# One full 32-bit matmul per product instead of three float32r matmuls on split operands

## The chip, the cores and the metric

The kernel runs on one core of one Trainium2 chip. The time is the device time of one launch in microseconds (us). Of the kernel before three runs were timed, and one execution was recorded by the profiler. The engines are TensorE (PE, with its weight loads PEld), VectorE (DVE), ScalarE (ACT), GpSimd (POOL) and SyncE (SP).

## The reference

1024 tokens (4 x 256) with 256 features go through two gated blocks. The first normalises each token, picks one of four experts by its token id and applies a gated product with that expert's 256 x 256 matrix, used three times; the second normalises again and applies a base matrix plus the low-rank matrix (rank 16) of the one of eight experts that has the largest router logit.

```python
def reference(x, ids, ctx, g_xattn, g_ffn, W_base, b_base, router_W, A, Bw):
    h = layernorm(x)
    e = minimum(clip(ids, 0, 12499) // 3125, 3)            # expert of a token
    y = (silu(h @ ctx[e].T) * (h @ ctx[e].T)) @ ctx[e].T   # the same matrix as gate, up and down
    x = x + tanh(g_xattn[0]) * y
    h = layernorm(x)
    base   = h @ W_base.T + b_base
    expert = argmax(softmax(h @ router_W.T))               # one of 8
    low    = (h @ A.T) * onehot(expert)                    # 8 x 16 = 128 columns
    x = x + tanh(g_ffn[0]) * (base + 2 * low @ Bw.T)
    return x
```

All values are float32.

## The kernel before, in words

The tokens are sorted by expert into 8 tiles of 128 rows: the sort is done on the chip at the start (DVE and PE), POOL then gathers the rows tile by tile. As a tile may hold rows of two experts, three extra passes follow the main ones for the experts whose first row lies inside a tile; so the first block has 11 passes (`PASSES`): seven main, three extra, one main.

A pass of the first block: ACT centres the tile (`centre`), PE turns it by two 128 x 128 transposes (`turn_x`), the turned tile is copied out of PSUM, PE multiplies it with the expert's matrix (`first_product`), ACT takes the SiLU, DVE the product with it (`gate_h`), PE turns that (`turn_a`), it is copied out, PE multiplies again (`second_product`), DVE adds the result to the tile (`residual1`). A tile of the second block (FFN): PE turns it (`turn_x1`), the copy, one product with 392 columns (`ffn_product`: base, low-rank and router together), DVE takes the largest logit and masks the low-rank part, PE turns it (`turn_hm`), the copy, the low-rank product (`delta_product`), DVE adds (`residual2`), POOL stores. ACT takes the statistics of the second normalisation (`stats2`).

The matmuls run on float32r operands, which hold a value's rounded upper part. So every operand that PE has turned is kept twice: ACT copies the upper part (`..._hi`, `upper`, `x_upper`), rounded to float32r, and DVE writes what is left (`..._lo`, `lower`, `x_lower`) from PSUM minus that. Every product over one 128-row half is then three matmuls (`passes`): upper x upper, upper x rest, rest x upper. The context matrices are split in the same way at the start: the rest of two of them on DVE, of the other two by a matmul with a negated identity (`ctx_rest`) and a copy on ACT.

Each engine has one queue, written out by hand and worked through strictly in order; semaphores join them. The loop `for i in ITERATIONS` stands in PE's, ACT's and DVE's program. In iteration i PE issues `first_product(i)`, `turn_a(i-1)`, `second_product(i-2)`, a filler matmul with a register load (`load_expert`) and the next `turn_x`; ACT `silu_of(i)`, `centre`, `upper` of pass i-1; DVE `x_lower`, the mean (`aggregate`), `gate_h(i)`, `lower` of pass i-1, `residual1(i-2)`, then `measure` of a later tile. From iteration 12 on the FFN tiles follow in the same manner: `ffn_product(j-1)`, `turn_x1(j+1)`, `delta_product(j-3)`, `turn_hm(j-2)`. POOL's program ends with eight stores, each behind the result of its tile.

Of the kernel before, what the change touches and what calls it, by code (L numbers as in the profile page):

```python
# [25 lines left out]
P = 128  # L26
# [8 lines left out]
def build_block(nc, x, token_ids, ctx_w, g_xattn, g_ffn, w_base, b_base, router_w, lora_a, lora_b, out):  # L35
# [46 lines left out]
    with ExitStack() as stack:  # L82
# [11 lines left out]
        neg_ident = sb("neg_ident", [P, P], F32R)  # L94
# [43 lines left out]
        ctx_hi = sb("ctx_hi", [P, E, KC, D], F32R)  # L138
        ctx_lo = sb("ctx_lo", [P, E, KC, D], F32R)
# [3 lines left out]
        ffn_hi = sb("ffn_hi", [P, KC, FW], F32R)  # L143
        ffn_lo = sb("ffn_lo", [P, KC, FW], F32R)
        lora_b_nat = sb("lora_b_nat", [P, KC, GR])
        lora_b_ctr = sb("lora_b_ctr", [P, KC, GR])
        lora_b_hi = sb("lora_b_hi", [P, D], F32R)
        lora_b_lo = sb("lora_b_lo", [P, D], F32R)
# [8 lines left out]
        xT = sb("xT", [P, T + E - 1, 2, KC, P], F32R)  # L157
        silu = sb("silu", [P, 2, D])
        act = sb("act", [P, 2, D])
        aT_hi = sb("aT_hi", [P, 2, KC, P], F32R)  # L160
        aT_lo = sb("aT_lo", [P, 2, KC, P], F32R)
        x1T_hi = sb("x1T_hi", [P, 2, KC, P], F32R)
        x1T_lo = sb("x1T_lo", [P, 2, KC, P], F32R)
# [8 lines left out]
        hmT_hi = sb("hmT_hi", [P, 2, P], F32R)  # L172
        hmT_lo = sb("hmT_lo", [P, 2, P], F32R)
# [37 lines left out]
        neg_ident_done = sem("neg_ident_done")  # L211
# [16 lines left out]
        ctx_hi_done = sem("ctx_hi_done")  # L228
        ctx_lo_dve = sem("ctx_lo_dve")
        ctx_rest_done = sem("ctx_rest_done")  # L230
        ctx_lo_done = sem("ctx_lo_done")
        ffn_turned = sem("ffn_turned")
        ffn_hi_done = sem("ffn_hi_done")
        ffn_lo_done = sem("ffn_lo_done")
        lora_b_turned = sem("lora_b_turned")
        lora_b_hi_done = sem("lora_b_hi_done")
        lora_b_lo_done = sem("lora_b_lo_done")
# [8 lines left out]
        xT_hi_done = sem("xT_hi_done")  # L246
        xT_lo_done = sem("xT_lo_done")
# [4 lines left out]
        aT_hi_done = sem("aT_hi_done")  # L252
        aT_lo_done = sem("aT_lo_done")
# [4 lines left out]
        x1T_hi_done = sem("x1T_hi_done")  # L258
        x1T_lo_done = sem("x1T_lo_done")
# [9 lines left out]
        hmT_hi_done = sem("hmT_hi_done")  # L269
        hmT_lo_done = sem("hmT_lo_done")  # L270
# [4 lines left out]

        def passes(hi, lo, w_hi, w_lo):

            return ((hi, w_hi), (hi, w_lo), (lo, w_hi))
# [134 lines left out]
        def _(sc):  # L413
# [8 lines left out]
            def ctx_lower(e):  # L422
                sc.wait_ge(ctx_rest_done, e - 1)
                sc.activation(ctx_lo[:, e].rearrange("p c n -> p (c n)"), ps_ctx[e][:], ACT.Copy).then_inc(ctx_lo_done, 1)

            sc.wait_ge(consts_pool, CONSTS)
            sc.activation(neg_ident[:], ident[:], ACT.Copy, scale=-1.0).then_inc(neg_ident_done, 1)
            sc.wait_ge(gates_in, 32)
            sc.activation(gates[:], gates_raw[:], ACT.Tanh).then_inc(gates_done, 1)
            ctx_upper(0)  # L430
            ctx_upper(1)
            ctx_upper(2)
            ctx_upper(3)
            ctx_lower(2)
            ctx_lower(3)


# [9 lines left out]
            def ffn_upper(k):  # L447
                sc.wait_ge(ffn_turned, k + 1)
                sc.activation(ffn_hi[:, k], ps_ffn[0][:, 0:FW], ACT.Copy).then_inc(ffn_hi_done, 1)

            def lora_b_upper():
                sc.wait_ge(lora_b_turned, 1)
                sc.activation(lora_b_hi[:], ps_ffn[0][:, 0:D], ACT.Copy).then_inc(lora_b_hi_done, 1)


            def extra_x(e):

                if e == 1:
                    sc.wait_ge(xT_lo_done, T)
                sc.activation(xT[:, T + e - 1].rearrange("p a c n -> p (a c n)"),  # L460
                              xT[:, bass.ds(extra_at[e - 1], 1)].rearrange("p t a c n -> p (t a c n)"),
                              ACT.Copy).then_inc(extra_x_done, 1)

            def upper(i, ps, n, hi, turned, done, used):

                sc.wait_ge(turned, i + 1)
                if i >= 2:
                    sc.wait_ge(used, i - 1)
                sc.activation(hi, ps[:, 0:n], ACT.Copy).then_inc(done, 1)  # L469
# [6 lines left out]
            def x_upper(t):  # L476
                sc.wait_ge(xT_done, t + 1)
                sc.activation(xT[:, t, 0].rearrange("p c n -> p (c n)"), ps_turned[t % 2][:, 0:D], ACT.Copy,
                              scale=-1.0).then_inc(xT_hi_done, 1)
# [11 lines left out]
            def hm_upper(t):  # L491
                upper(t, ps_hmT, P, hmT_hi[:, t % 2], hmT_done, hmT_hi_done, delta_done)

            def x1_upper(t):
                upper(t, ps_x1_turned[t % 2], D, two(x1T_hi, t), x1T_done, x1T_hi_done, ffn_done)
# [15 lines left out]
            x_upper(0)  # L511
            centre(2)
            x_upper(1)
# [6 lines left out]
            for i in ITERATIONS:  # L520
                j = i - FFN_AT
                for t in TURN_IN.get(i - 1, ()):
                    x_upper(t)
# [4 lines left out]
                if a_pass(i - 1):  # L528
                    upper(i - 1, ps_aT, D, two(aT_hi, i - 1), aT_done, aT_hi_done, y_done)
                if j == 0:  # L530
                    x1_upper(0)
                    x1_upper(1)
                if a_tile(j):
                    stats2(j)
                if a_tile(j - 2):
                    hm_upper(j - 2)
                if j >= 1 and a_tile(j + 1):
                    x1_upper(j + 1)
# [4 lines left out]
                if 0 <= i - FFN_WEIGHTS_AT < KC:  # L543
                    ffn_upper(i - FFN_WEIGHTS_AT)
                if i == FFN_WEIGHTS_AT + KC:
                    lora_b_upper()

        @block.tensor
        def _(pe):
# [10 lines left out]
            def ctx_rest(e):  # L560

                if e == 2:
                    pe.wait_ge(neg_ident_done, 1)
                pe.wait_ge(ctx_hi_done, e + 1)
                pe.matmul(ps_ctx[e][:], neg_ident[:], ctx_hi[:, e].rearrange("p c n -> p (c n)"), start=False, stop=True,
                          skip_group_check=True).then_inc(ctx_rest_done, 1)

            def turn_ffn(k):
                pe.wait_ge(ffn_centred, 4)
                if k >= 1:  # L570
                    pe.wait_ge(ffn_lo_done, k)
# [4 lines left out]
            def turn_lora_b():  # L576
                pe.wait_ge(lora_b_scaled, 1)
                pe.wait_ge(ffn_lo_done, KC)
# [10 lines left out]
            def turn_x(t):  # L589
                pe.wait_ge(centred, t + 1)  # L590
                if t == 1:
                    pe.wait_ge(ctx_lo_done, 1)
                if t >= 2:
                    pe.wait_ge(xT_lo_done, t - 1)
                turn(ps_turned[t % 2], xc[:, t], xT_done)

            def turn_a(p):
                pe.wait_ge(act_done, p + 1)
                if p >= 1:
                    pe.wait_ge(aT_lo_done, p)  # L600
                turn(ps_aT, act[:, p % 2], aT_done)

            def turn_x1(t):
                pe.wait_ge(x1_done, passes_before_ffn(t))
                if t == 0:
                    pe.wait_ge(xT_lo_done, T)
                elif t == 1:
                    pe.wait_ge(aT_lo_done, NP)
                else:
                    pe.wait_ge(x1T_lo_done, t - 1)  # L610
                turn(ps_x1_turned[t % 2], xs[:, t], x1T_done)

            def turn_hm(t):
                pe.wait_ge(hm_done, t + 1)
                if t >= 1:
                    pe.wait_ge(hmT_lo_done, t)
# [13 lines left out]
            def product(ps, p, vT_hi, vT_lo):  # L630

                kind, n = PASSES[p]
                for k in range(KC):
                    if kind == "main":
                        w_hi, w_lo = (w[:].rearrange("p e c n -> p (e c n)")[:, bass.ds(expert[n] + k * D, D)]
                                      for w in (ctx_hi, ctx_lo))
                    else:
                        w_hi, w_lo = ctx_hi[:, n, k], ctx_lo[:, n, k]
                    for m, (v, w) in enumerate(passes(vT_hi[:, k], vT_lo[:, k], w_hi, w_lo)):
                        last = pe.matmul(ps, v, w, start=(k == 0 and m == 0), stop=(k == KC - 1 and m == 2))  # L640
                return last

            def first_product(p):
                kind, n = PASSES[p]
                if kind == "main":
                    pe.wait_ge(xT_lo_done, n + 1)
                else:
                    pe.wait_ge(extra_x_done, n)
                if p == 0:
                    pe.wait_ge(ctx_lo_dve, 2)  # L650
                    pe.wait_ge(ctx_lo_done, E - 2)
                if p >= 2:
                    pe.wait_ge(act_done, p - 1)
                product(ps_first[p % 2][:, 0:D], p, xT[:, COL[p], 0], xT[:, COL[p], 1]).then_inc(h_done, 1)

            def second_product(p):
                pe.wait_ge(aT_lo_done, p + 1)
                if p >= 2:
                    pe.wait_ge(x1_done, p - 1)
                product(y_of(p), p, aT_hi[:, p % 2], aT_lo[:, p % 2]).then_inc(y_done, 1)  # L660

            def ffn_product(t):
                pe.wait_ge(x1T_lo_done, t + 1)
                if t == 0:
                    pe.wait_ge(ffn_lo_done, KC)
                    pe.wait_ge(lora_b_lo_done, 1)
                if t == 1:
                    pe.wait_ge(x1_done, NP)
                if t == 2:
                    pe.wait_ge(xT_lo_done, T)  # L670
# [4 lines left out]
                for k in range(KC):  # L675
                    for m, (v, w) in enumerate(passes(x1T_hi[:, t % 2, k], x1T_lo[:, t % 2, k], ffn_hi[:, k], ffn_lo[:, k])):
                        last = pe.matmul(ps_second[t % NB][:, 0:FW], v, w, start=(k == 0 and m == 0),  # L677
                                         stop=(k == KC - 1 and m == 2), skip_group_check=True)
                last.then_inc(ffn_done, 1)

            def delta_product(t):
                pe.wait_ge(hmT_lo_done, t + 1)
                for m, (v, w) in enumerate(passes(hmT_hi[:, t % 2], hmT_lo[:, t % 2], lora_b_hi[:], lora_b_lo[:])):
                    last = pe.matmul(ps_second[t % NB][:, 0:D], v, w, start=False, stop=(m == 2), skip_group_check=True)
# [328 lines left out]
```

## Time and profile before

| | before |
|---|---|
| three runs | 66.81, 67.93, 68.43 us; median 67.93 |
| profiled execution: span | 66.4 us (its time is not listed apart from its span) |
| PE busy, matmuls | 47.6 us (72%), 312 |
| DVE, ACT, POOL busy | 43.4, 37.2, 36.3 us |
| chain that ended last | PE 45%, DMA 12%, ACT 11%, DVE 10%, issue 8%, POOL 8% |

Busy time is the time in which an engine had at least one instruction running; matmuls overlap each other, so the start-to-start distance tells more than their own length. The span runs from the first to the last instruction. In a row of the timeline the first number is the start in us from the span's start, the second the length; a bracket at the end gives the idle time before and what ended it. The chain of waits is followed back from the last instruction.

### The profile page before, as it was taken

How to read it: one execution, taken by the hardware profiler on the slowest of the kernel's cores; microseconds unless marked ns; L12 is line 12 of the kernel's file. 1: busy time of each engine (PE TensorE's matmuls, PEld its weight loads, DVE VectorE, ACT ScalarE, POOL GpSimd, SP SyncE). 2: the span in 40 equal slices, each digit the busy share in tenths (PEclk: the TensorE clock that was granted, in tenths of full speed). 3: DMA queues.
4: the chain of work that ended last, by engine and by line, in shares of the span. 5: the costliest groups of instructions: out<-in, count | busy, mean ns of one | idle time of the engine just before them, and what ended most of it. 6: DMA issues, size and time to landing. Idle time of an engine off the chain costs nothing.

```text
span 66.4 us, 1235 instructions
## 1 busy us (share of the span) xinstructions
PE 47.6 (72%) x312; PEld 41.7 (63%) x312; DVE 43.4 (65%) x170; ACT 37.2 (56%) x109; POOL 36.3 (55%) x67
## 2 busy tenths in 40 slices
PE   0015995229579999989999997778999999953000
PEld 0004972116175997979989896668999999932000
DVE  0048998374484859878768888626879999875000
ACT  5301668347685586677776464239999888411000
POOL 5800078869987626849100000079994878788700
PEclk9999999998555699999999999999999999999975
DMA  0479993533322000000000000000000222222220
GB/s 0 34 158 362 349 132 94 126 72 109 74 84 79 0 0 0 10 0 0 5 0 0 0 0 10 0 0 0 0 5 0 79 84 79 84 84 79 79 79 0
DMA packets 4951, 3.90 MB, mean 59 GB/s; under 512 B 2888, under 2 KB 4432, under 8 KB 4944
## 3 DMA queue, kind: packets, MB, share of 16 engines
q0 software_dynamic: 768, 2.10, 10.8%
q1 hardware_dynamic: 3888, 1.72, 10.5%
q8 instruction: 3, 0.05, 0.3%
q10 hardware_dynamic: 288, 0.00, 0.2%
q14 instruction: 4, 0.03, 0.2%
HBM read 2.77 MB, written 1.05 MB: 57 GB/s over the span
## 4 chain that ended last, share of the span: by engine, by line
PE 45%; DMA 12%; ACT 11%; DVE 10%; issue 8%; POOL 8%; SPq 1%; ACTq 0%; DVEq 0%
PE ps_ffn L677 7%; DMA ctx_nat<-in_ctx 7%; PE ps_hmT L640 6%; DMA xs<-in_x,row_of 5%; PE ps_h L640 5%; POOL out_x L398 5%; PE ps_y L640 5%; ACT xc L474 4%; PE ps_aT L586 4%; PE ps_ffn L640 3%; PE ps_x1T L586 3%; ACT silu L489 2%; PE ps_xT L677 2%; POOL xs L352 2%; PE ps_aT L556 2%
## 5 line engine op out<-in xcount | busy, mean ns | idle before, releaser
L390 POOL TENSOR_TENSOR res<-xs,bias 128x256 f32<-128x256 f32 x8 | 5.6, 734 | 11.8 <-DVE xs L889 11.8
L352 POOL DMA_INDIRECT xs<-in_x,row_of x8 | 7.9, 985 | 7.2 <-DVE row_of L795 5.3
L398 POOL DMA_INDIRECT out_x<-res,row_of x8 | 8.1, 1011 | 2.9 <-DVE res L916 1.7
L358 POOL TENSOR_TENSOR rstd<-var,minus_half 128x1 f32<-128x1 f32 x8 | 4.5, 568 | 4.0 <-DVE var L856 3.9
L640 PE MATMUL ps_h<-ctx_hi,xT 128*128 (+1 forms) x24 | 6.4, 326 | 0.2 <-DVE xT L927 0.2
L474 ACT ACTIVATE xc<-xs,mv 128x256 f32<-128x256 f32 x8 | 4.0, 504 | 3.1 <-DVE mv L852 2.9
L867 DVE TENSOR_TENSOR aT_lo<-ps_aT,aT_hi 128x256 fp32r<-128x256 f32 x11 | 4.6, 420 | 1.6 <-ACT aT_hi L469 1.4
L640 PE MATMUL ps_hmT<-ctx_hi,xT 128*128 (+1 forms) x20 | 5.4, 332 | 0.0
L640 PEld LDWEIGHTS ps_h<-ctx_hi,xT 128*128 128x128 f32 x24 | 4.7, 213 | 0.6 <-issue 0.5
L586 PE MATMUL ps_aT<-ident,act 128*128 128x128 f32 x22 | 4.5, 288 | 0.6 <-DVE aT_lo L867 0.6
L469 ACT ACTIVATE aT_hi<-ps_aT 128x256 fp32r<-128x256 f32 x11 | 4.1, 374 | 1.2 <-PE ps_aT L586 1.2
L848 DVE BATCH_NORM_STATS2 stat<-xs 128x6 f32<-128x256 f32 x8 | 3.4, 422 | 1.6 <-DMA xs<-in_x,row_of 1.6
L489 ACT ACTIVATE silu<-ps_h,rstd 128x256 f32<-128x256 f32 x6 | 2.8, 475 | 2.7 <-PE ps_h L640 2.1
L506 ACT ACTIVATE stat_out<-xs,neg_mean 128x256 f32<-128x256 f32 x8 | 4.1, 510 | 0.3
L873 DVE SCALAR_TENSOR_TENSOR act<-ps_h,rstd,silu 128x256 f32<-128x256 f32 x6 | 2.9, 484 | 1.9 <-ACT silu L489 1.9
L640 PE MATMUL ps_y<-ctx_hi,aT_hi 128*128 (+1 forms) x12 | 3.9, 325 | 0.2 <-DVE aT_lo L867 0.2
L640 PEld LDWEIGHTS ps_hmT<-ctx_hi,xT 128*128 128x128 f32 x20 | 4.0, 218 | 0.0
L586 PE MATMUL ps_x1T<-ident,xc 128*128 128x128 f32 x8 | 2.0, 334 | 2.8 <-ACT xc L474 2.8
L469 ACT ACTIVATE hmT_hi<-ps_hmT 128x128 fp32r<-128x128 f32 x8 | 2.2, 275 | 3.0 <-PE ps_hmT L619 2.9
L873 DVE SCALAR_TENSOR_TENSOR act<-ps_hmT,rstd,silu 128x256 f32<-128x256 f32 x5 | 2.4, 482 | 2.1 <-ACT silu L489 2.1
L586 PE MATMUL ps_xT<-ident,xc 128*128 128x128 f32 x8 | 2.2, 364 | 2.1 <-ACT xc L474 1.9
L640 PE MATMUL ps_h<-ctx_lo,xT 128*128 (+1 forms) x12 | 3.7, 304 | 0.0
(188 smaller groups left out, 179.2 us busy)
## 6 DMA issues: line engine op xcount, KB each, us to landing
ctx_nat<-in_ctx SPq DMA_DIRECT2D x4, 256.0 KB, 5.0
ffn_nat<-in_L_ffn_W_base SPq DMA_DIRECT2D x1, 256.0 KB
ffn_nat<-in_L_ffn_A SPq DMA_DIRECT2D x1, 128.0 KB
bias_raw<-in_L_ffn_b_base SPq DMA_DIRECT2D x1, 128.0 KB, 5.1
lora_b_nat<-in_L_ffn_Bw SPq DMA_DIRECT2D x2, 64.0 KB, 4.6
xs<-in_x,row_of POOLq DMA_INDIRECT x8, 3.1
out_x<-res,row_of POOLq DMA_INDIRECT x8
ids<-in_itok_BxS SPq DMA_DIRECT2D x1, 4.0 KB, 2.7
```

The source lines that it names most:

```text
L352: pool.indirect_dma_start(xs[:, t, :], None, x_rows, bass.IndirectOffsetOnAxis(row_of[:, t:t + 1], 0)).then_inc(rows_in[t], 16)
L358: pool.tensor_tensor(column(rstd1, t), column(var1, t), minus_half[:, 0:1], ALU.pow).then_inc(rstd1_done, 1)
L390: pool.tensor_tensor(res[:, t], xs[:, t], bias[:], ALU.add).then_inc(biased, 1)
L398: pool.indirect_dma_start(out_rows, bass.IndirectOffsetOnAxis(column(row_of, t), 0), res[:, t, :], None).then_inc(rows_out, 16)
L469: sc.activation(hi, ps[:, 0:n], ACT.Copy).then_inc(done, 1)
L474: sc.activation(xc[:, t], xs[:, t], ACT.Identity, bias=mv1[:, t, 0:1], scale=-1.0).then_inc(centred, 1)
L489: sc.activation(silu[:, p % 2], ps_first[p % 2][:, 0:D], ACT.Silu, scale=column(rstd1, COL[p])).then_inc(silu_done, 1)
L586: last = pe.transpose(ps[:, k * P:(k + 1) * P], source[:, k * P:(k + 1) * P], ident[:])
L640: last = pe.matmul(ps, v, w, start=(k == 0 and m == 0), stop=(k == KC - 1 and m == 2))
L677: last = pe.matmul(ps_second[t % NB][:, 0:FW], v, w, start=(k == 0 and m == 0), stop=(k == KC - 1 and m == 2), skip_group_check=True)
L867: dve.tensor_tensor(lo, ps[:, 0:n], hi.bitcast(F32), ALU.subtract).then_inc(lo_done, 1)
L873: dve.scalar_tensor_tensor(out=act[:, p % 2], in0=ps_first[p % 2][:, 0:D], scalar=column(rstd1, COL[p]), in1=silu[:, p % 2], op0=ALU.mult, ...
```

## The change

Each operand is kept once, in full float32, under one name (`ctxT`, `ffnT`, `lora_bT`, `xT`, `aT`, `x1T`, `hmT`), and each product over one 128-row half is one matmul on it. The subtractions, the negated identity, `ctx_rest` and the ACT copies of x1 are gone; the turned x1 tile is now copied by DVE (`keep_x1`), the other operands by ACT. The order of the loops is kept, and the waits name the copy instead of the lower part.

```diff
-        def passes(hi, lo, w_hi, w_lo):
-            return ((hi, w_hi), (hi, w_lo), (lo, w_hi))
...
-            def ctx_upper(e):
+            def keep_ctx(e):
                 sc.wait_ge(ctx_turned, e + 1)
-                sc.activation(ctx_hi[:, e].rearrange("p c n -> p (c n)"), ps_ctx[e][:], ACT.Copy).then_inc(ctx_hi_done, 1)
+                sc.activation(ctxT[:, e].rearrange("p c n -> p (c n)"), ps_ctx[e][:], ACT.Copy).then_inc(ctx_kept, 1)
...
-            def upper(i, ps, n, hi, turned, done, used):
+            def keep_a(p):
+                sc.wait_ge(aT_done, p + 1)
+                if p >= 2:
+                    sc.wait_ge(y_done, p - 1)
+                sc.activation(two(aT, p), ps_aT[:, 0:D], ACT.Copy).then_inc(aT_kept, 1)
...
             def turn_a(p):
                 pe.wait_ge(act_done, p + 1)
                 if p >= 1:
-                    pe.wait_ge(aT_lo_done, p)
+                    pe.wait_ge(aT_kept, p)
                 turn(ps_aT, act[:, p % 2], aT_done)
...
-            def product(ps, p, vT_hi, vT_lo):
+            def product(ps, p, vT):
                 kind, n = PASSES[p]
                 for k in range(KC):
...
-                    for m, (v, w) in enumerate(passes(vT_hi[:, k], vT_lo[:, k], w_hi, w_lo)):
-                        last = pe.matmul(ps, v, w, start=(k == 0 and m == 0), stop=(k == KC - 1 and m == 2))
+                    last = pe.matmul(ps, vT[:, k], w, start=(k == 0), stop=(k == KC - 1))
...
             def delta_product(t):
-                pe.wait_ge(hmT_lo_done, t + 1)
-                for m, (v, w) in enumerate(passes(hmT_hi[:, t % 2], hmT_lo[:, t % 2], lora_b_hi[:], lora_b_lo[:])):
...
+                pe.wait_ge(hmT_kept, t + 1)
+                pe.matmul(ps_second[t % NB][:, 0:D], hmT[:, t % 2], lora_bT[:], start=False, stop=True,
+                          skip_group_check=True).then_inc(delta_done, 1)
...
-            def x1_lower(t):
...
+            def keep_x1(t):
+                dve.wait_ge(x1T_done, t + 1)
+                if t >= 2:
+                    dve.wait_ge(ffn_done, t - 1)
+                dve.tensor_copy(two(x1T, t), ps_x1_turned[t % 2][:, 0:D]).then_inc(x1T_kept, 1)
```

PE's queue before, in one iteration of the extra passes (`ps_hmT` and `ps_ffn1` are the PSUM banks that a first and a second product write there):

```order
L640 MATMUL ps_hmT<-ctx_hi,xT 128x256
L640 MATMUL ps_hmT<-ctx_lo,xT 128x256
L640 MATMUL ps_hmT<-ctx_hi,xT 128x256 x2
L640 MATMUL ps_hmT<-ctx_lo,xT 128x256
L640 MATMUL ps_hmT<-ctx_hi,xT 128x256
L586 MATMUL ps_aT<-ident,act 128x128 x2
L640 MATMUL ps_ffn1<-ctx_hi,aT_hi 128x256
L640 MATMUL ps_ffn1<-ctx_lo,aT_hi 128x256
L640 MATMUL ps_ffn1<-ctx_hi,aT_lo 128x256
L640 MATMUL ps_ffn1<-ctx_hi,aT_hi 128x256
L640 MATMUL ps_ffn1<-ctx_lo,aT_hi 128x256
L640 MATMUL ps_ffn1<-ctx_hi,aT_lo 128x256
```

The same iteration, and the one after it, in the changed kernel:

```order
L593 MATMUL ps_hmT<-ctxT,xT 128x256 x2
L541 MATMUL ps_aT<-ident,act 128x128 x2
L593 MATMUL ps_ffn1<-ctxT,aT 128x256 x2
L528 MATMUL ps_ffn0<-ident,ffn_ctr 128x128 x3
L529 MATMUL ps_ffn0<-ident,ffn_ctr 128x8
L593 MATMUL ps_h<-ctxT,xT 128x256 x2
L541 MATMUL ps_aT<-ident,act 128x128 x2
L593 MATMUL ps_y<-ctxT,aT 128x256 x2
```

Six matmuls of a product became two; the turns stand where they stood.

DVE's queue before, in one iteration of the main passes and up to the mean of the next (L927 is `x_lower`, L867 `lower`):

```order
L927 SCALAR_TENSOR_TENSOR xT<-ps_xT,xT 128x256
L852 BN_AGGR mv1<-stat1 128x2
L873 SCALAR_TENSOR_TENSOR act<-ps_h,rstd1,silu 128x256
L856 TENSOR_SCALAR var1<-mv1 128x1
L867 TENSOR_TENSOR aT_lo<-ps_aT,aT_hi 128x256
L889 SCALAR_TENSOR_TENSOR xs<-ps_y,gate_own,xs 128x256
L848 BN_STATS stat1<-xs 128x6
L927 SCALAR_TENSOR_TENSOR xT<-ps_x1T,xT 128x256
```

And in the changed kernel:

```order
L784 BN_AGGR mv1<-stat1 128x2
L798 SCALAR_TENSOR_TENSOR act<-ps_h,rstd1,silu 128x256
L788 TENSOR_SCALAR var1<-mv1 128x1
L814 SCALAR_TENSOR_TENSOR xs<-ps_y,gate_own,xs 128x256
L780 BN_STATS stat1<-xs 128x6
```

The two subtractions left the queue, so the mean (`BN_AGGR`) no longer stands behind one, nor the residual behind the other.

PE's queue before, in the FFN, one tile (`ps_h` and `ps_ffn1` are the banks of two tiles' results):

```order
L677 MATMUL ps_h<-ffn_hi,x1T_hi 128x392
L677 MATMUL ps_h<-ffn_lo,x1T_hi 128x392
L677 MATMUL ps_h<-ffn_hi,x1T_lo 128x392
L677 MATMUL ps_h<-ffn_hi,x1T_hi 128x392
L677 MATMUL ps_h<-ffn_lo,x1T_hi 128x392
L677 MATMUL ps_h<-ffn_hi,x1T_lo 128x392
L586 MATMUL ps_aT<-ident,xs 128x128 x2
L684 MATMUL ps_ffn1<-lora_b_hi,hmT_hi 128x256
L684 MATMUL ps_ffn1<-lora_b_lo,hmT_hi 128x256
L684 MATMUL ps_ffn1<-lora_b_hi,hmT_lo 128x256
L619 MATMUL ps_hmT<-ident,hm 128x128
```

The same tile, up to the next one's product, in the changed kernel:

```order
L628 MATMUL ps_h<-ffnT,x1T 128x392 x2
L541 MATMUL ps_aT<-ident,xs 128x128 x2
L634 MATMUL ps_ffn1<-lora_bT,hmT 128x256
L574 MATMUL ps_hmT<-ident,hm 128x128
L628 MATMUL ps_ffn0<-ffnT,x1T 128x392 x2
```

A tile's six matmuls of 392 columns and three of 256 became two and one; the turns between them stayed.

## Rows read from the trace of the kernel before

**Rows 1.** The page, parts 1 and 2: totals, and the clock in 40 slices.

```profile
PE 47.6 (72%) x312; PEld 41.7 (63%) x312; DVE 43.4 (65%) x170; ACT 37.2 (56%) x109; POOL 36.3 (55%) x67
...
PEclk9999999998555699999999999999999999999975
```

**Rows 2.** Busy us by stretch: length, PE, PEld, DVE, ACT, POOL, clock, DMA, GB/s.

```profile
17.70:29.00 11.30, 9.96 (x61) 8.58 (x61) 8.47 (x30) 8.00 (x23) 7.22 (x11) 0.77 0.09 26
29.00:41.00 12.00, 11.96 (x96) 11.38 (x96) 9.15 (x25) 8.07 (x20) 2.64 (x4) 1.00 0.01 2
...
45.10:55.30 10.20, 10.19 (x67) 9.88 (x68) 8.81 (x44) 9.26 (x38) 8.71 (x12) 1.00 0.08 27
```

**Rows 3.** Chain of waits in order of time: start, us, what; products and turns.

```profile
19.32 1.29 PE ps_hmT L640 x6
...
31.15 0.71 PE ps_h L640 x6
...
33.61 0.22 PE ps_aT L586 x2
...
46.66 1.07 PE ps_ffn L677 x6
...
51.24 0.36 PE ps_ffn L684 x3
```

**Rows 4.** Groups of instructions, PEld: busy us, mean ns, idle before.

```profile
L677 PEld LDWEIGHTS ps_ffn<-ffn_hi,x1T_hi 128*128 128x128 f32 x8 | 1.5, 189 | 1.0 <-DVE x1T_lo L867 1.0
```

**Rows 5.** Timeline of DVE and ACT before the first SiLU.

```profile
14.56 0.14 DVE L856 TENSOR_SCALAR var<-mv 128x1 f32<-128x1 f32 x1
14.84 0.42 DVE L927 SCALAR_TENSOR_TENSOR xT<-ps_xT,xT 128x256 fp32r<-128x256 f32 x1
15.18 0.17 DVE L852 BATCH_NORM_AGGREGATE mv<-stat 128x2 f32<-128x6 f32 x1
...
17.71 0.47 ACT L489 ACTIVATE silu<-ps_h,rstd 128x256 f32<-128x256 f32 x1 [0.54 <-issue]
```

**Rows 6.** Timeline of ACT and DVE, 23 to 31 us: the SiLUs.

```profile
23.30 0.47 ACT L489 ACTIVATE silu<-ps_h,rstd 128x256 f32<-128x256 f32 x1 [0.63 <-PE ps_h L640]
...
25.43 0.48 ACT L489 ACTIVATE silu<-ps_hmT,rstd 128x256 f32<-128x256 f32 x1 [0.35 <-PE ps_hmT L640]
25.54 0.41 DVE L927 SCALAR_TENSOR_TENSOR xT<-ps_x1T,xT 128x256 fp32r<-128x256 f32 x1
...
27.88 0.48 ACT L489 ACTIVATE silu<-ps_h,rstd 128x256 f32<-128x256 f32 x1 [0.39 <-PE ps_h L640]
...
30.25 0.48 ACT L489 ACTIVATE silu<-ps_hmT,rstd 128x256 f32<-128x256 f32 x1 [0.35 <-PE ps_hmT L640]
```

**Rows 7.** Chain of waits, 40 to 46 us.

```profile
40.13 0.22 PE ps_aT L586 x2
40.35 0.72 PE ps_y L640 x6
...
41.08 0.43 DVE aT_lo L867
...
41.64 0.42 PE ps_aT L586 x2
...
44.64 0.43 DVE x1T_lo L867
...
45.12 1.33 PE ps_ffn L677 x6
```

**Rows 8.** Timeline of POOL and DVE at the end.

```profile
57.55 0.96 POOL L398 DMA_INDIRECT out_x<-res,row_of  x1 [0.44 <-DVE res L916]
...
58.27 0.47 DVE L916 SCALAR_TENSOR_TENSOR res<-ps_ffn,rstd,res 128x256 f32<-128x256 f32 x1
...
59.45 1.04 POOL L398 DMA_INDIRECT out_x<-res,row_of  x1 [0.20 <-issue]
...
62.05 0.96 POOL L398 DMA_INDIRECT out_x<-res,row_of  x1 [0.30 <-issue]
```

More of the change, by code:

```diff
@@ L489, in silu_of, with keep_hm @@
                 sc.activation(silu[:, p % 2], ps_first[p % 2][:, 0:D], ACT.Silu, scale=column(rstd1, COL[p])).then_inc(silu_done, 1)
[L491 to L495, printed above, removed]
+            def keep_hm(t):
+                sc.wait_ge(hmT_done, t + 1)
+                if t >= 2:
+                    sc.wait_ge(delta_done, t - 1)
+                sc.activation(hmT[:, t % 2], ps_hmT[:, 0:P], ACT.Copy).then_inc(hmT_kept, 1)
             def stats2(t):
@@ L528, in _ @@
                 if a_pass(i - 1):
[L529 to L532, printed above, removed]
+                    keep_a(i - 1)
                 if a_tile(j):
@@ L535, in _ @@
                 if a_tile(j - 2):
[L536 to L538 removed]
+                    keep_hm(j - 2)
                 for e in EXTRA_COPIED_IN.get(i, ()):
@@ L675, in ffn_product @@
                 for k in range(KC):
-                    for m, (v, w) in enumerate(passes(x1T_hi[:, t % 2, k], x1T_lo[:, t % 2, k], ffn_hi[:, k], ffn_lo[:, k])):
-                        last = pe.matmul(ps_second[t % NB][:, 0:FW], v, w, start=(k == 0 and m == 0),
-                                         stop=(k == KC - 1 and m == 2), skip_group_check=True)
+                    last = pe.matmul(ps_second[t % NB][:, 0:FW], x1T[:, t % 2, k], ffnT[:, k], start=(k == 0),
+                                     stop=(k == KC - 1), skip_group_check=True)
                 last.then_inc(ffn_done, 1)
             def delta_product(t):
-                pe.wait_ge(hmT_lo_done, t + 1)
-                for m, (v, w) in enumerate(passes(hmT_hi[:, t % 2], hmT_lo[:, t % 2], lora_b_hi[:], lora_b_lo[:])):
-                    last = pe.matmul(ps_second[t % NB][:, 0:D], v, w, start=False, stop=(m == 2), skip_group_check=True)
-                last.then_inc(delta_done, 1)
+                pe.wait_ge(hmT_kept, t + 1)
+                pe.matmul(ps_second[t % NB][:, 0:D], hmT[:, t % 2], lora_bT[:], start=False, stop=True,
+                          skip_group_check=True).then_inc(delta_done, 1)
             pe.wait_ge(consts_pool, CONSTS)
@@ L949, in _ @@
                 j = i - FFN_AT
-                for t in TURN_IN.get(i - 1, ()):
-                    x_lower(t)
                 if a_tile(j - 1):
@@ L962, in _ @@
                     top_expert(j - 1)
-                if a_pass(i - 1):
-                    lower(i - 1, ps_aT, D, two(aT_hi, i - 1), two(aT_lo, i - 1), aT_hi_done, aT_lo_done, y_done)
                 if a_tile(j - 3) and not a_pass(i - 2):
                     residual2(j - 3)
-                if a_tile(j - 2):
-                    hm_lower(j - 2)
                 if a_tile(j - 1):
```

178 lines of the change are left out of this document (54 added, 124 removed).

## The prediction

> **What bounds the kernel now.** I read the page's totals first, then the busy time by stretch, then the chain of waits in order of time, then the timeline around the places where the chain changes engine. TensorE (PE) is the busiest engine, but it has only 72% of the span, and the clock digits show one stretch at half speed, about 16 to 23 us [rows 1]. The table by stretch says where that average comes from [rows 2]: from 29.0 to 41.0 us PE is busy 11.96 of 12.00 us, and from 45.1 to 55.3 us 10.19 of 10.20. So two stretches, 22 us together, belong to PE alone, and there nothing that VectorE (DVE) or ScalarE (ACT) saves can be seen. From 17.7 to 29 us no engine is full: a ring of waits sets the pace. From 41.0 to 45.1 us the chain of waits runs through copies on ACT and DVE [rows 7], and the last 8 us are GpSimd's (POOL's) stores [rows 8].
>
> **What a product costs, before and after.** Six matmuls of 256 columns take 0.71 us at full clock, 0.1185 each, and 1.29 us, 0.215 each, at half clock [rows 3]; six of 392 columns take 1.07, or 0.178 each; three of the low-rank ones take 0.36. A product over one 128-row half is three of them now: 0.355 us, or 0.535 us for 392 columns. Afterwards each such group is one matmul on 32-bit operands, which no row of this trace shows outside a transpose. Its price decides everything, so I bound it from both sides. The low end is the transpose: two of 128 columns on 32-bit data take 0.22 us [rows 3], 0.11 per 128 columns, which for 256 columns is 0.22. The high end is four float32r matmuls, 4 x 0.1185 = 0.474: the old code multiplies upper x upper, upper x rest and rest x upper and leaves out rest x rest; a full product has all four. One step inside that end lies four sweeps of 256 columns without the per-instruction rest: 0.427 (at half clock 0.215 is just 256 columns at 1.2 GHz, so at 2.4 GHz a sweep is 0.107). I take **0.45 us** for 256 columns (1.72 for two at half clock) and 0.68 for 392, by the row nearest in kind: it multiplies, where a transpose only moves data. The Trainium skill, "FP8 and Floating Point Precision", section "TensorE Precision Notes", speaks against the change here: it says that true FP32 takes four passes through the array, all four combinations of high and low parts. By that rule the sum is the one below; by the transpose's row it would be that of the first rival. No run here has yet shown it.
>
> So a product of one pass (two halves) goes from 0.71 to 0.90, **+0.19**; one of the FFN's from 1.07 to 1.36, **+0.29**; a low-rank one from 0.355 to 0.45, **+0.09**. What the change takes away is on the other engines: 32 DVE subtractions (0.42 us for one of 256 columns [rows 5]; eight are replaced by plain copies of the same size), 11 ACT copies, and two PE matmuls of 512 columns.
>
> **The sum, stretch by stretch.**
> 1. *Up to the first SiLU.* At 14.84 DVE forms the lower part of x tile 0, and only then, at 15.18, the mean of tile 2; the instruction before the two started at 14.56 and is short [rows 5]; ACT, which works in order, centres tile 2 after that, then two weight means and a register load, and starts the first SiLU at 17.71. Without the subtraction the mean follows at about 14.65, as closely as it now follows the subtraction's end: **-0.53**. The removed lower parts of the context weights end earlier than the x rows arrive; they cost nothing now and save nothing.
> 2. *Ring, 17.7 to 30.25.* SiLU, centring, turning of the next x tile and the next first product follow each other. The first round has a product at half clock: 1.72 for 1.29, +0.43; the second has one partly at half clock, some +0.3. The rounds after run 23.30, 25.43, 27.88, 30.25, that is 2.13, 2.45 and 2.37 [rows 6]. In the second of these DVE came late: a lower part at 25.54 held back the mean that ACT's next centring needs. That goes, but PE now needs per round two products, two turns and a filler matmul of 512 columns (an estimate: twice a 256-column one, 0.22): 0.90 + 0.90 + 0.22 + 0.22 + 0.22 = 2.46. So PE replaces the ring as the bound: +0.33, 0, and in the last round, which has no filler, the ring of 2.13 + 0.19 = 2.32 holds: -0.05. Points 1 and 2 together: **+0.5**.
> 3. *30.25 to 40.13.* Five first and five second products, PE full: 10 x 0.19 = **+1.9**. The savings of DVE and ACT are covered by PE here; without that cover they would be worth 0.42 us a pass.
> 4. *40.35 to 45.12.* Now: a product, a wait for DVE's lower part (41.08), a turn, a product, another wait, a product, a turn, ACT's copy and DVE's lower part (44.64), then the first FFN product [rows 7]: 4.77 us. Afterwards ACT's single copies lie beside products, and PE runs three products and a turn without a gap, 3 x 0.90 + 0.22, then the last turn with its latency 0.42, DVE's copy 0.42 and 0.05 to start: 3.81. **-0.96**.
> 5. *FFN.* PE full. POOL's final chain hangs on the result of tile 4, which follows FFN product 6: seven products and four low-rank ones, 7 x 0.29 + 4 x 0.09 = **+2.4**. DVE's and ACT's work per tile falls under that cover, since both lose an operation.
> 6. *End.* After that result POOL issues stores back to back: one at 57.55 that waited for DVE, later ones up to 62.05 that waited only for POOL itself [rows 8]. Result 5 starts at 58.27 and would come 0.4 later, still before its store at 59.45. **0**.
>
> Sum: 0.5 + 1.9 - 0.96 + 2.4 = **+3.8 us**. On the profiled execution that is 66.4 + 3.8 = 70.2 us of span. Its own time is not listed beside the span; the median of the three runs is 67.93, 1.5 above the span, and they spread over 1.6 us, so I carry the 1.5 over: **71.7 us**. With 0.427 per product the same steps give +2.5 (70.4), with 0.474 +5.2 (73.1).
>
> **The rivals.**
> - *Two sweeps are enough.* If a 32-bit product goes like the transposes, 0.22 per 256 columns, PE stops being the bound: an FFN tile takes 1.76 us now (1.07 + 0.22 + 0.36, and 0.11 for a single turn [rows 3]) and is then paced by ACT, whose 9.26 us of 10.20 are 1.6 of those 1.76, about 1.3 without the copy that moves to DVE: 3 us less over seven tiles; some 2 us go in point 3 and the waits of points 1, 2 and 4 go whole: about 60 us, **faster**. It decides below a price of 0.38 per product, where the gains of points 1 and 4 pay for the rest. For it: the transposes are the only 32-bit rows there are. Against it: they multiply nothing, and four half products are more work than the three that take 0.355 now. The Trainium skill, "Perfetto Trace Analysis", section "Engine Utilization", halves the output rate for FP32_LOW_HIGH; taken as the whole price, that is this rival. Chance 0.06.
> - *The stationary load comes into the open.* A weight load shows 0.189 us [rows 4] and now starts every 0.12, beside the matmul before it. If a 32-bit operand must be loaded in two parts and one of them cannot overlap, each product pays 0.12 more, which at the rate of the sum (some 6 us per 0.1 us of price) gives +7: about 79 us. Against it: each sweep pair of 0.21 is longer than a load. Chance 0.05.
> - *The half-clock stretch moves.* The clock is near half in three of the page's slices [rows 1]. Longer matmuls in it could end it sooner (about -1) or, if it lasts a round more, cost some 2 more: 70.7 to 73.7. Chance 0.08, inside the range.
> - *The change doesn't do what it says*: the order shows one matmul per product on operands that are 32-bit, so I give this nothing of its own.
>
> **The numbers.** The forecast has 0.81. The range 69.9 to 74.0 takes in the two price ends, the clock's rival and half a microsecond of spread; outside it are the first two rivals and some 0.09 of tails. This kernel's measurement tells a change from none at about 2%, that is below 66.6 or above 69.3. Faster 0.05 (the first rival), within 2% 0.05 (the first rival at a middle price, or the forecast's low tail), slower 0.90.
>
> **What would show it.** In the profile after: the start-to-start distance of products inside a pass near 0.43 to 0.47 (or 0.22, or 0.57: the rivals); PE full from about 24 us to the last FFN product, with the gap at 41 to 45 us gone; FFN tiles 2.1 us apart instead of 1.76; the first SiLU half a microsecond earlier; DVE and ACT near 33 us busy instead of 43 and 37; the last four stores paced by POOL as now. I am wrong if products are shorter than 0.38, or if PE shows waits for weight loads.

## The result, and the profile after

The changed kernel takes **69.38 us** (median of 4 runs, 69.00 to 70.41); the kernel before, timed beside it, 68.17. The ratio is **1.0346, 95% interval 1.0255 to 1.0438**: slower, by less than the forecast of 71.7. The median lies half a microsecond under the low end of the forecast's range, 69.9; the ratio, set on the 67.93 from which the forecast started, gives 70.3, inside it. The ratio says more than the medians, because the executions of the kernel before fall into groups (near 66.8, 67.9 and 68.4 us, which an experiment below traces to the clock) and the ratio leaves the slower groups out. The changed kernel's profiled execution is a run of 69.36 us with a span of 67.6: 1.76 lie around the span, not 1.5. By that the profile of before belongs to a run near 68.2.

The page of the changed kernel, parts 1 and 2, against [rows 1]:

```profile
PE 51.6 (76%) x242; PEld 37.5 (55%) x242; DVE 33.9 (50%) x138; ACT 32.9 (49%) x98; POOL 36.2 (54%) x67
...
PEclk9999999985699999999999999999999999999995
```

TensorE is 4 us busier, VectorE 9.5 and ScalarE 4.3 us less. The digits show something the change was not meant to touch: half clock over about two slices, where [rows 1] have about four. Busy time by stretch (length, PE, PEld, DVE, ACT, POOL, clock, DMA, GB/s), against [rows 2]:

```profile
17.70:29.00 11.30, 10.60 (x57) 8.25 (x56) 6.24 (x21) 8.01 (x24) 8.15 (x15) 0.98 0.09 27
29.00:41.00 12.00, 12.00 (x66) 10.15 (x65) 5.06 (x14) 6.60 (x18) 1.71 (x2) 1.00 0.00 1
...
45.10:57.00 11.90, 11.90 (x51) 7.66 (x50) 8.33 (x41) 7.64 (x32) 9.35 (x13) 1.00 0.10 35
```

PE has no idle time from 29 to 41 and from 45.1 to 57 us, while DVE has dropped from 9.15 to 5.06 in the first of these: the relief is there, and behind a full PE it buys nothing. From 17.7 to 29 us the mean clock is 0.98 where it was 0.77. The chain of waits (start, us, what) gives the prices:

```profile
15.78 1.72 PE ps_h L593 x4
...
32.12 0.86 PE ps_hmT L593 x4
...
40.63 0.87 PE ps_y L593 x4
...
41.49 0.44 PE ps_aT L541 x2
41.93 0.87 PE ps_ffn L593 x4
42.80 0.86 PE ps_y L593 x4
43.66 0.27 PE ps_x1T L541 x2
...
43.95 0.43 DVE x1T L848
...
44.43 1.58 PE ps_ffn L628 x4
...
49.42 0.43 PE ps_ffn L634 x2
...
49.97 1.32 PE ps_h L628 x4
...
52.05 1.32 PE ps_ffn L628 x4
...
60.65 1.04 POOL out_x L377
...
61.99 0.96 POOL out_x L377
```

A product of a pass (two halves) takes 0.86 us where [rows 3] have 0.71; so one 32-bit matmul of 256 columns costs **0.432 us**. An FFN product takes 1.32 instead of 1.07, a low-rank one 0.43 instead of 0.36, and FFN products start 2.08 us apart. Each 32-bit matmul stands in the trace as two MATMUL records with a weight load each (a product is x4, not x2). Those loads stay hidden, as the group's mean and idle time show (PEld, against [rows 4]):

```profile
L628 PEld LDWEIGHTS ps_ffn<-ffnT,x1T 128*128 128x128 f32 x16 | 2.7, 190 | 1.8 <-DVE x1T L848 0.5
```

And the timeline of DVE and ACT at the first block's start and at its sixth SiLU, against [rows 5, 6]:

```profile
14.65 0.18 DVE L784 BATCH_NORM_AGGREGATE mv<-stat 128x2 f32<-128x6 f32 x1
...
17.52 0.48 ACT L457 ACTIVATE silu<-ps_h,rstd 128x256 f32<-128x256 f32 x1 [0.75 <-PE ps_h L593]
...
29.13 0.47 ACT L457 ACTIVATE silu<-ps_hmT,rstd 128x256 f32<-128x256 f32 x1 [0.51 <-PE ps_hmT L593]
```

The mean of tile 2 starts at 14.65, half a microsecond earlier, and yet the first SiLU comes only 0.19 earlier: ACT now stands idle for 0.75 us before it, and what ends that idle time is PE, whose first product ran at half clock (1.72). The sixth SiLU starts 1.12 earlier than in the profile of before, where 0.5 later was forecast. So two questions are open: is the slowdown really the price on PE, and what is the clock's part in it?

### The profile page after: what moved, and what is told of

The parts are those of the page before. It is cut to its first block, busy times and chain, and to the rows that moved or that the text cites. A ratio compares the mean times of both kernels' runs of the same rounds, so it can differ in the third digit from the quotient of the medians.

```text
span 67.6 us, 1014 instructions
## 1 busy us (share of the span) xinstructions
PE 51.6 (76%) x242; PEld 37.5 (55%) x242; DVE 33.9 (50%) x138; ACT 32.9 (49%) x98; POOL 36.2 (54%) x67
## 3 DMA queue, kind: packets, MB, share of 16 engines
q1 hardware_dynamic: 3888, 1.72, 10.3%
## 4 chain that ended last, share of the span: by engine, by line
PE 63%; DMA 12%; POOL 7%; issue 5%; DVE 3%; ACT 3%; SPq 1%
PE ps_h L593 9%; PE ps_ffn L628 8%; PE ps_y L593 8%; PE ps_hmT L593 7%; DMA ctx_nat<-in_ctx 7%; PE ps_ffn L593 6%; DMA xs<-in_x,row_of 5%; PE ps_aT L541 5%; POOL out_x L377 5%; PE ps_xT L628 4%; PE ps_x1T L541 4%; ACT xc L442 2%; PE ps_h L628 2%; POOL xs L331 2%; PE ps_aT L519 2%
## 5 line engine op out<-in xcount | busy, mean ns | idle before, releaser
L593 PE MATMUL ps_h<-ctxT,xT 128*128 (+1 forms) x24 | 7.2, 427 | 0.0
L628 PE MATMUL ps_ffn<-ffnT,x1T 128*128 128x392 f32 x16 | 6.0, 499 | 0.3 <-DVE x1T L848 0.3
L593 PE MATMUL ps_y<-ctxT,aT 128*128 (+1 forms) x24 | 6.2, 380 | 0.0
L593 PE MATMUL ps_hmT<-ctxT,xT 128*128 (+1 forms) x20 | 5.3, 386 | 0.0
L593 PEld LDWEIGHTS ps_h<-ctxT,xT 128*128 128x128 f32 x24 | 4.8, 212 | 0.7
L593 PE MATMUL ps_ffn<-ctxT,aT 128*128 (+1 forms) x20 | 5.1, 380 | 0.0
L437 ACT ACTIVATE aT<-ps_aT 128x256 f32<-128x256 f32 x11 | 4.1, 377 | 0.8 <-PE ps_aT L541 0.8
L593 PEld LDWEIGHTS ps_y<-ctxT,aT 128*128 128x128 f32 x24 | 4.2, 190 | 0.4
L471 ACT ACTIVATE stat_out<-xs 128x256 f32<-128x256 f32 x8 | 3.3, 412 | 1.3 <-DVE xs L814 1.1
L580 PE MATMUL ps_ffn<-in_slot,ones_bf 128*128 128x512 bf16 x8 | 3.9, 538 | 0.0
```

The lines of the kernel that those rows point to most:

```text
L437: sc.activation(two(aT, p), ps_aT[:, 0:D], ACT.Copy).then_inc(aT_kept, 1)
L580: pe.matmul(ps_ffn[0][:], ones_bf[:], in_slot[:, 0:4].rearrange("p c m -> p (c m)"), start=True, stop=True)
L593: last = pe.matmul(ps, vT[:, k], w, start=(k == 0), stop=(k == KC - 1))
L628: last = pe.matmul(ps_second[t % NB][:, 0:FW], x1T[:, t % 2, k], ffnT[:, k], start=(k == 0), stop=(k == KC - 1), skip_group_check=True)
```

## The experiments

**Price alone.** Four kernels keep the change's single copies, waits and order, and replace each 32-bit matmul by n identical float32r matmuls on the copy (rounded to float32r). They add up the product of the upper parts n times and leave out the rest terms, so they stand for times, not for results:

```diff
-                    last = pe.matmul(ps, vT[:, k], w, start=(k == 0), stop=(k == KC - 1))
+                    for m in range(n):      # n = 3, 4, 1, 2
+                        last = pe.matmul(ps, vT[:, k], w, start=(k == 0 and m == 0), stop=(k == KC - 1 and m == n - 1))
```

*Three:*

> The changed kernel with each 32-bit matmul replaced by three identical float32r matmuls on the single, rounded copy (so the rest terms of the products are left out of the result; copies, waits and order stay those of the change). A product over one 128-row half then takes 3 x 0.1185 = 0.355 us, as before the change. Theory (the price on TensorE alone made the change slower): the time falls below both kernels. From 0.432 to 0.355 is 0.077 us, at some 60 us of time per us of price about 4.6 us less than the changed kernel; as TensorE stops being full in places, 64.5 to 66 us, 3 to 5% below the kernel before, and the FFN tiles are again 1.76 us apart. Rival (the single copies, above all VectorE's copy of x1, or the new waits cost the time): the time stays within 1% of the changed kernel, about 69 us. Rival 2 (the savings of VectorE and ScalarE are worth nothing even with TensorE's price back): the time of the kernel before, 68 us.

*Four:*

> As the kernel with three, with four identical float32r matmuls per product (again the rest terms are left out of the result): 4 x 0.1185 = 0.474 us for 256 columns against the 0.432 of a 32-bit matmul. Theory (price alone): 0.042 us more at 60 us per us is +2.5, about 71.9 us against the changed kernel's 69.4; FFN tiles near 2.25 us apart. Rival (a 32-bit matmul costs something beside its own length, such as an exposed weight load): four float32r matmuls are then not slower than one 32-bit matmul, 69.4 us or less.

*One:*

> As the kernel with three, with a single float32r matmul per product (rest terms left out of the result): 0.1185 us for 256 columns, and 0.18 for 392. Theory: TensorE is no longer the bound anywhere, and what is left are the waits of the first block and ScalarE in the FFN: about 56 to 60 us. It shows where the line of time against price bends: with 60 us per us of price all the way down it would be 69.4 - 0.31 x 60 = 50.6. Rival (the copies and waits bound the changed kernel): above 64 us.

*Two:*

> As the kernel with three, with two identical float32r matmuls per product (the rest terms are left out of the result): 2 x 0.1185 = 0.237 us for 256 columns, the price of the first rival (0.22, about 60 us). Theory: from one to three matmuls the time rose from 59.9 to 65.9 us; the line of 60 us per us of price holds only where TensorE is full, so two lie nearer to one than to three: 60.5 to 62.5 us. Rival (the line is straight, 25 us per us of price below three as well): 62.9 us.

| matmuls per half product | price, 256 columns | median us | against before (95%) |
|---|---|---|---|
| 1 float32r | 0.1185 | 59.92 | 0.8915 (0.879 to 0.904) |
| 2 float32r | 0.237 | 62.94 | 0.9411 (0.931 to 0.951) |
| 3 float32r | 0.355 | 65.91 | 0.9816 (0.968 to 0.995) |
| one 32-bit (the change) | 0.432 | 69.38 | 1.0346 (1.026 to 1.044) |
| 4 float32r | 0.474 | 71.79 | 1.0717 (1.054 to 1.090) |

Rows of the chain of waits, an FFN product with four, with three, and with two:

```profile
47.66 1.44 PE ps_ffn L630 x8
```

```profile
42.95 1.06 PE ps_ffn L630 x6
```

```profile
40.24 0.71 PE ps_ffn L630 x4
```

The 1.32 of the change lies between four and three matmuls, and so does its time. With four the time is 71.79 where the price alone gave 71.9. The straight line from three to four would put 0.432 at 69.7, and the change takes 69.38: no cost of the 32-bit matmul shows beside its length. With three, that is at the old price with the new copies, the kernel is faster than before (65.91), though by 1.8% in the ratio where 3 to 5% was expected: the copies and waits are not what costs time, they save some. The rivals of these two runs fall. One float32r matmul per product is 11% faster than the kernel before and within the 56 to 60 us expected, but it drops both rest terms of every product, so it is another computation, not a version of this one.

With two, my expectation missed and its rival hit: 62.94 where 60.5 to 62.5 was expected and a straight line gave 62.9. From one matmul to three the time rises by 25 us per us of price, from the third on by 45 to 57. The bend fits PE no longer being full: from 44 to 48 us, in the FFN of both, PE is busy 4.00 of 4.00 us with three matmuls and 2.67 with two. Below the bend other engines end the chain, as with one matmul:

```profile
37.28 0.61 ACT stat_out L474 x2
...
46.13 0.96 POOL out_x L377
...
52.61 0.96 POOL out_x L377
```

There ScalarE's statistics and then the stores make the chain. Why it is so straight below three is not settled: these two kernels also differ in their clock (mean 0.82 in the profiled run with one, 0.96 with two).

**One block each.** First the second block alone (the first as before, split):

```diff
-                    for m, (v, w) in enumerate(passes(x1T_hi[:, t % 2, k], x1T_lo[:, t % 2, k], ffn_hi[:, k], ffn_lo[:, k])):
-                        last = pe.matmul(ps_second[t % NB][:, 0:FW], v, w, ...)
+                    last = pe.matmul(ps_second[t % NB][:, 0:FW], x1T[:, t % 2, k], ffnT[:, k], ...)
```

> The first block as before the change (split operands, three matmuls), the FFN and low-rank products as after it (one 32-bit matmul each). Theory: seven products at 1.32 instead of 1.07 and four low-rank ones at 0.43 instead of 0.36 give 7 x 0.25 + 4 x 0.07 = +2.0; the single copy of x1 ahead of the first FFN product gives back some 0.4: +1.6, about 2.4% slower than the kernel before, and the FFN tiles 2.08 us apart. Rival (the FFN hides it, because ScalarE or GpSimd's stores bound it): within 0.5 us of the kernel before.

The median is 69.38, the ratio 1.0246 with an interval of 0.981 to 1.069, too wide to decide by itself. The trace decides. Its chain of waits:

```profile
40.44 0.70 PE ps_y L624 x6
...
44.30 0.44 DVE x1T L896
...
44.78 1.58 PE ps_ffn L660 x4
...
61.00 1.04 POOL out_x L390
```

From the second product at 40.44 to the first FFN product it is 4.34 us against 4.77 of [rows 7]: the single copy of x1 gives 0.43. From there to the third last store (at 61.00) it is 16.22 against 45.12 to 59.45, 14.33: +1.89. Together +1.46 where 1.6 was expected, so the rival, by which ScalarE or the stores hide the FFN, falls.

Then the converse, the first block as after the change and the FFN split as before:

> The first block as after the change (one 32-bit matmul per half product, single copies), the FFN and low-rank products as before it (split, three matmuls). Theory: what the changed kernel has beyond the one with only the FFN changed. From the starts in both traces the first block up to the first FFN product costs -0.7 us (44.43 against 45.12), of which the shorter half-clock stretch gives some 1.2; the x1 chain stays split, so 0.4 of the gain at 40 to 45 us is not had: the span is within 0.5 us of the kernel before's when that has its long half-clock stretch, 1 to 1.5 us above it when it has the short one: 67.5 to 68.5 us. Rival (first block and FFN share the slowdown evenly, by their numbers of products): +1.2 us or more above the median of before, 69 us. It should show the short half-clock stretch (3.4 us, as the changed kernel) if that comes from what the change does in the first block.

```profile
40.68 0.86 PE ps_y L616 x4
...
44.90 1.34 PE ps_ffn L652 x6
```

68.19 us, ratio 1.0203 (1.009 to 1.032). This chain of waits has 4.22 us there: 0.55 of the gain is the first block's own, the other 0.43 the x1 copy's. The time is in the expected range and under the rival's 69 us (an even share by numbers of products). But the ratio, taken against the kernel before's runs at a higher clock, makes it +1.4 us, so the time alone does not refute an even share. The steps at equal clock do: by the next section's figures the first block's part is -0.51 + 0.40 + 1.45 - 0.55 = +0.8, the FFN's with its copy 1.91 - 0.43 = +1.5. The half-clock stretch of its profile was short, as expected (about two slices), but one profile does not show that the change makes it so.

**The clock.** Both kernels, with filler matmuls whose results nobody reads, at the three places where PE idles before the first products:

```diff
+            def filler(n):
+                for _ in range(n):
+                    pe.matmul(ps_ffn[0][:], ones_bf[:], in_slot[:, 0:4].rearrange("p c m -> p (c m)"), start=True, stop=True)
...
+            filler(8)          # 10 in the changed kernel
             turn_x(0)
+            filler(6)
             turn_x(1)
...
+                    if t == 3:
+                        filler(6)  # 2 in the changed kernel
                     turn_x(t)
```

> The kernel before with 20 more filler matmuls of 512 columns, whose results nothing reads, in the places where TensorE idles between 10.5 and 14.6 us. Theory: the half-clock stretch (6.8 us in the trace of before, from 15.96) follows that idle time, not the products; with the idle time filled TensorE stays at full clock through the first products. Then the first two rounds of the first block are 2.1 to 2.4 us instead of 2.9 and 2.7: 1 to 2 us less, 65.5 to 66.7 us. Rival (the clock drops whatever TensorE did, or the fillers themselves hold up the first transposes): 67.5 us or more.

> The changed kernel with 18 more filler matmuls in the same places. Theory: here the half-clock stretch is 3.4 us long and costs less, so the fillers gain less, 0.5 to 1 us: 68.3 to 68.9 us. The difference to the kernel before with fillers is then the change at equal clock: the steps with a price of 0.432 per half product give 10 x 0.15 in the extra passes, -0.97, and 1.8 in the FFN, and about +0.4 in the ring: +2.4 to +2.8 us. Rival (the shorter half-clock stretch was the whole reason that the change came out below the forecast, and price has no part in it): the difference is +3.8 us.

Before with fillers: 66.83 us, and its ten runs lie within 66.66 to 67.02, where those of the kernel before beside it reach from 66.71 to 68.39. The changed kernel with fillers: 69.05. The difference is **2.2 us**, just below the 2.4 to 2.8 expected and far from the rival's 3.8. Both times lie slightly above what was expected of them (65.5 to 66.7 and 68.3 to 68.9): the fillers gain the changed kernel 0.3 us, not 0.5 to 1. The page's clock, a stretch by engines, the SiLUs (timeline) and the chain of waits, before with fillers:

```profile
PEclk9999999999999999999999999999999999999975
```

```profile
10.00:14.00 4.00, 4.00 (x18) 1.85 (x17) 2.35 (x13) 2.03 (x4) 3.08 (x4) 1.00 0.40 98
```

```profile
17.87 0.47 ACT L489 ACTIVATE silu<-ps_h,rstd 128x256 f32<-128x256 f32 x1 [0.53 <-issue]
...
29.08 0.47 ACT L489 ACTIVATE silu<-ps_hmT,rstd 128x256 f32<-128x256 f32 x1 [0.35 <-PE ps_hmT L640]
```

```profile
38.91 0.22 PE ps_aT L586 x2
39.13 0.72 PE ps_y L640 x6
...
43.90 1.34 PE ps_ffn L677 x6
...
46.86 1.18 PE ps_xT L677 x6
...
55.57 0.47 DVE res L924
```

And the same of the changed kernel with fillers:

```profile
PEclk9999999999999999999999999999999999999855
```

```profile
10.00:14.00 4.00, 3.67 (x18) 1.58 (x18) 1.31 (x7) 0.67 (x2) 3.08 (x4) 1.00 0.43 98
```

```profile
17.36 0.47 ACT L457 ACTIVATE silu<-ps_h,rstd 128x256 f32<-128x256 f32 x1 [0.54 <-issue]
...
28.97 0.47 ACT L457 ACTIVATE silu<-ps_hmT,rstd 128x256 f32<-128x256 f32 x1 [0.51 <-PE ps_hmT L593]
```

```profile
40.25 0.22 PE ps_aT L541 x2
40.47 0.87 PE ps_y L593 x4
...
44.27 1.58 PE ps_ffn L628 x4
...
57.85 0.48 DVE res L849
```

With PE kept busy from 10 to 14 us, the clock stays at its upper level through the first products in both; it falls only in the last two or three slices. These two traces therefore compare the change at equal clock, and the next section reads its steps from them. The fillers make the kernel before steadier, not better than its best runs: against those the ratio is 0.9989 (0.995 to 1.003).

**The kernel before once more**, for a profile of a short execution:

> The kernel before once more, unchanged, to see a profile of one of its short executions (its thirteen runs beside the last kernels fall into three groups: span 65.0 to 65.2 at a mean clock of 0.95, 65.9 to 66.2 at 0.926, 66.4 to 66.7 at 0.905). Theory: the profile shown of before had the long half-clock stretch by chance; a run of 66.7 to 66.9 us has a shorter one, near 3.4 us as in the changed kernel, its sixth SiLU starts about 1.1 us earlier (near 29.1 instead of 30.25), and from there to the end nothing differs from the profile shown. Rival: the stretch is as long, and the microsecond lies elsewhere, in the gathers or the stores.

It came out as one of the longest instead (68.43 us, span 66.7), so the short group was not seen. What it shows is the other end:

```profile
PEclk9999999955555589999999999999999999999995
```

```profile
30.61 0.47 ACT L489 ACTIVATE silu<-ps_hmT,rstd 128x256 f32<-128x256 f32 x1 [0.35 <-PE ps_hmT L640]
```

```profile
40.45 0.22 PE ps_aT L586 x2
```

The half clock lasts six to seven slices here, a slice being 1.67 us, and the sixth SiLU starts at 30.61, 0.36 after the 30.25 of [rows 6]; its last turn starts at 40.45 where [rows 7] have 40.13. So these two profiles differ before the sixth SiLU and hardly after it. That the shortest group has the short stretch is inferred from its mean clock (0.95 against 0.905), not seen.

**A version for the place where the change gains.** Before with fillers, and whole 32-bit products only in the second products of the last two passes:

```diff
+            for e in range(E):      # POOL, ahead of add_bias
+                pool.tensor_tensor(ctxT[:, e]..., ctx_hi[:, e]..., ctx_lo[:, e]..., ALU.add).then_inc(ctx_kept, 1)
...
-                if a_pass(i - 1):
+                if a_pass(i - 1) and i - 1 >= TAIL:     # TAIL = NP - 2
+                    keep_a(i - 1)
+                elif a_pass(i - 1):
                     upper(i - 1, ps_aT, D, two(aT_hi, i - 1), aT_done, aT_hi_done, y_done)
...
+                if p >= TAIL:
+                    pe.wait_ge(ctx_kept, E)
+                    whole_product(y_of(p), p, aT[:, p % 2]).then_inc(y_done, 1)
```

> The kernel before with the 20 fillers, and with one 32-bit matmul per half product in one place only: the second products of the last two passes, whose operand is then copied once by ScalarE; GpSimd, idle between 29 and 40 us, adds the two parts of the context matrices up for it. Theory (the change gains where TensorE waits for VectorE's lower part and loses where TensorE is full): the stretch from the third last second product to the first FFN product goes from 4.77 to about 4.1 us (two products at 0.86 instead of 0.71, the two waits for a lower part gone, the x1 chain as before), nothing else moves: 0.7 us less than the kernel before with fillers, 66.1 us. Rival (another wait takes their place, or GpSimd's additions slow VectorE beside them): 66.7 us or more.

66.44 us, six runs within 66.32 to 66.48; 0.9891 of the kernel before (0.982 to 0.997), and faster than both kernels. It is 0.4 below the kernel with fillers, which was not timed beside it, and 0.3 short of the expectation. The chain of waits:

```profile
39.44 0.49 DVE act L910
...
39.97 0.44 PE ps_aT L601 x2
40.41 0.87 PE ps_ffn L665 x4
41.28 0.86 PE ps_y L665 x4
...
43.34 1.35 PE ps_ffn L706 x6
```

The two waits for a lower part of `aT` are gone, and the first FFN product starts 0.56 earlier (43.34 against 43.90); the turn at 39.97 now waits for DVE's product with the last SiLU, which is the next bound.

## Why the prediction came out as it did

The sign and the mechanism held: PE is the bound, one 32-bit matmul costs more of it than three float32r ones, and the savings on DVE and ACT count only where PE is not full. The time lies 2.3 us below the forecast of 71.7. About 1.6 of that is the sum: at equal clock the change costs 2.2 us, not 3.8. The rest, about 0.8, is the half-clock stretch, which the forecast took to be the same in both kernels: it costs the kernel before 1.1 us (67.93, the median that the forecast started from, against 66.83 with fillers) and the changed one 0.3 (69.38 against 69.05). Step by step, at equal clock (the two kernels with fillers):

- *The price.* Taken 0.45 per half product, measured 0.432: the lower of the two candidates near the top, four sweeps without a rest per instruction (0.427). The prediction had that value in its bounds and gave +2.5 for it; the pair shows +2.2. The Trainium skill, "FP8 and Floating Point Precision", section "TensorE Precision Notes", counts four passes for true FP32: the trace agrees in size, 0.432 against 0.1185 for one float32r matmul, or 3.6 times.
- *Point 1, the first SiLU.* -0.51 (17.36 against 17.87), forecast -0.53. Without fillers it was only -0.19: the prediction moved ACT's side of that start and left out that it also waits for PE's first product, which at half clock (15.78 to 17.50) ends last. This is the step that failed on the way to the first SiLU, while its price of 1.72 was exact.
- *Point 2, the ring.* +0.40 (28.97 - 17.36 against 29.08 - 17.87), so points 1 and 2 are -0.11, forecast +0.5. The mis-sized terms are the two rounds at half clock, +0.73, which are +0.3 at full clock, and the two PE-bound rounds, 2.46 each, which measure 2.38 to 2.39 at the lower price. In the trace shown of before the sum is -1.12, as there the half clock lasted longer; "could end sooner (about -1)" was named among the rivals, and that is what the two profiles differ by.
- *Point 3, the full stretch.* 28.97 to 40.25 is 11.28, 29.08 to 38.91 is 9.83: +1.45, forecast +1.9. Ten products by 0.15 instead of 0.19 are 1.5: the price alone.
- *Point 4, the gap.* 3.80 (40.47 to 44.27) against 4.77: -0.97, forecast -0.96. That the size fits so closely is luck: the three products took 2.60 for 2.70 and the last turn 0.30 for 0.42, but PE was not without a gap, as the first turn waits for DVE's product with the last SiLU and takes 0.44 for 0.22. The kernels with one block each split it into 0.55 for the first block's products and 0.43 for the x1 copy.
- *Point 5, the FFN.* To the result before the last three stores, 44.27 to 57.85 is 13.58, 43.90 to 55.57 is 11.67: +1.91, forecast +2.4. At the measured prices the same count, 7 x 0.25 + 4 x 0.08, gives 2.07. Of the last 0.16, 0.11 is the third product of the kernel before: it takes 1.18 there, not 1.07, as its first weight load, at 46.71, comes right behind DVE's lower part (46.23 to 46.65); so PE was not quite full before. The other 0.05 is not traced.
- *Point 6.* The stores are still paced by POOL. From that result to the end it is 9.55 of 67.4, and 9.63 of 65.2: -0.1, forecast 0.

These add up to -0.51 + 0.40 + 1.45 - 0.97 + 1.91 - 0.1 = +2.2, the difference of the two spans and of the two medians.

Of the rivals, the exposed weight load is out: loads of 190 ns stay beside the matmuls. *Two sweeps are enough* is out too, as the price is 0.432 and not 0.22, and its time was off: at 0.237 the kernel takes 62.94, not about 60. Its turning point of 0.38 lies where the runs put it: between 0.355 (65.91) and 0.432 (69.38) the line passes the 66.8 of the kernel before's short runs at 0.375, and its median of 67.93 at 0.40.

*The half-clock stretch moves* came true in the profile shown, but that longer matmuls move it is not shown. Kept busy, PE held its upper clock in the profiles of all three kernels with fillers, and their twenty runs stay within 0.4 us for each. Idle time alone does not settle it, though: the kernel with two matmuls was busy only 0.99 of 2.00 us at 10 to 12 and 0.66 at 12 to 14, much like the changed kernel, and its profiled run showed no half clock there. Whether the change itself makes the short stretch likelier remains open: three of its four runs have the higher mean clock (0.96, the fourth 0.924), and the kernel before has runs of both kinds.

## What to carry to other kernels

Before a product is made of fewer and wider matmuls, price one of each kind in the stage where TensorE is full: there the instruction count means nothing, and work taken off other engines returns nothing. Where TensorE waits for a second copy, the wider matmul pays, even at 1.2 times the price, so use it in that place alone. And when two traces of a short program are compared, compare their clock digits first: a half-clock stretch of another length moved 1 us here, half of what the change costs at equal clock.

## What the runs showed of the hardware

A 32-bit matmul of 128 x 128 x 256 takes 0.432 us at the upper clock (0.86 for two) and 0.86 at the lower (1.72 for two), and is recorded as two matmuls and two weight loads, so counts of instructions of both kernels (312 and 242) do not compare. Four float32r matmuls in its place take 0.47: 1.44 against 1.32 for an FFN product of two halves. And one program on one core has executions 1.7 us apart, with mean granted clocks from 0.95 down to 0.905; its two profiles have an early half-clock stretch of about four and of six to seven slices. In the time ahead of that stretch, 20 matmuls that nobody reads brought ten runs of it within 0.36 us, near its shortest.
